# Channel sums of four layer norms, some on TensorE and later in its order, and the scale and bias of two norms on ScalarE

**Profiler page.** How to read it: one execution, slowest core, us unless ns; L and a number is a source line. 1 busy time by engine, 2 the same in 40 slices (tenths; PEclk the granted TensorE clock), 3 DMA queues, 4 the chain that set the end, 5 groups by cost and what they waited for, 6 DMA issues and landing times.

```text
span 2280.1 us, 29909 instructions
## 1 busy us (share of the span) xinstructions
PE 2174.9 (95%) x9988; PEld 1800.4 (79%) x9988; DVE 1793.4 (79%) x2860; ACT 1186.7 (52%) x1979; POOL 1107.0 (49%) x1067
## 2 busy tenths in 40 slices
PE   6678999999999999999999999999999999999997
PEld 3367888888887888888888888888888888888887
DVE  7688887887878788787879878787987878797522
ACT  5645545555545555555555555555555555455444
POOL 3844454455545445554545455544545454453433
PEclk9779999999999999999999999999999999999999
DMA  9734444343444434344444444444444444434435
GB/s 311 237 102 133 138 133 128 107 133 102 143 115 124 133 107 132 110 135 118 130 125 115 124 118 126 124 124 124 115 133 117 124 118 124 124 111 121 134 116 144
DMA packets 479851, 298.41 MB, mean 131 GB/s; under 512 B 71120, under 2 KB 472656, under 8 KB 479696
## 3 DMA queue, kind: packets, MB, share of 16 engines
q1 hardware_dynamic: 474992, 284.59, 42.9%
q10 hardware_dynamic: 4704, 11.87, 1.5%
HBM read 273.07 MB, written 23.07 MB: 130 GB/s over the span
## 4 chain that ended last, share of the span: by engine, by line
PE 61%; DVE 17%; POOL 11%; issue 6%; ACT 5%; DMA 0%; SPq 0%; POOLq 0%; DVEq 0%; ACTq 0%
PE wide L1842 38%; PE bank L1842 23%; POOL H L747 3%; POOL G L747 3%; DVE e L1502 2%; DVE gt L1635 2%; DVE kk L1590 2%; DVE G L1639 2%; DVE mw L1499 1%; ACT L914 1%; DVE sw L1510 1%; POOL hs L734 1%; POOL hs L753 1%; POOL hs L739 1%; DVE e L1520 1%
## 5 line engine op out<-in xcount | busy, mean ns | idle before, releaser
L747 POOL TENSOR_TENSOR G<-gt,G 128x512 fp32r<-128x512 f32 (+1 forms) x272 | 385.4, 1419 | 423.5 <-ACT gt L1083 370.5
L1842 PE MATMUL wide<-G,ring 128*128 128x512 f32 (+1 forms) x2176 | 529.1, 392 | 8.3 <-DVE G L1639 8.1
L1842 PE MATMUL wide<-H,ring 128*128 128x512 f32 (+1 forms) x2176 | 522.1, 391 | 2.3 <-ACT H L1080 2.3
L1842 PEld LDWEIGHTS wide<-G,ring 128*128 128x128 f32 x2176 | 391.3, 189 | 88.3 <-DVE G L1639 15.1
L1842 PEld LDWEIGHTS wide<-H,ring 128*128 128x128 f32 x2176 | 395.6, 190 | 78.0 <-ACT H L1080 3.0
L747 POOL TENSOR_TENSOR H<-gt,H 128x512 fp32r<-128x512 f32 (+1 forms) x136 | 184.9, 1373 | 257.0 <-ACT gt L1083 257.0
L1842 PE MATMUL wide<-hx,ring 128*128 128x512 f32 (+1 forms) x1088 | 262.7, 394 | 2.5 <-DVE hx L1625 1.4
L1842 PE MATMUL bank<-kk,wcs 128*128 128x256 f32 x1024 | 242.0, 379 | 2.3 <-DVE kk L1593 2.2
L1842 PE MATMUL bank<-xn,wcs 128*128 128x256 f32 x1024 | 241.7, 379 | 0.4 <-DMA wcs<-w_cs 0.4
L1842 PEld LDWEIGHTS wide<-hx,ring 128*128 128x128 f32 x1088 | 197.8, 191 | 47.3 <-DVE hx L1625 1.8
L914 ACT ACT_TABLE_LOAD x170 | 218.1, 1283 | 3.0
(11 more groups left out here) (251 smaller groups left out, 3436.4 us busy)
## 6 DMA issues: line engine op xcount, KB each, us to landing
ring<-wlo SPq DMA_DIRECT2D x680, 256.0 KB, 3.2
wcs<-w_cs SPq DMA_DIRECT2D x256, 256.0 KB, 4.3
wlo<-st_hi SPq DMA_DIRECT2D x20, 512.0 KB, 6.5
cin<-c_in SPq DMA_DIRECT2D x64, 128.0 KB, 3.5
st<-h ACTq DMA_DIRECT2D x16, 512.0 KB, 5.8
out<-hres SPq DMA_DIRECT2D x32, 256.0 KB, 3.5
tpq<-tg SPq DMA_DIRECT2D x4, 896.0 KB, 5.9
pq<-tpq SPq DMA_DIRECT2D x62, 52.0 KB, 2.6
```

The source lines that it names most:

```text
L747: eng.tensor_tensor(split_to(u, i, 1), gt[:, i % 2, 0:width(u)], split_to(u, i, 0), ALU.subtract).then_inc(*c_pool.step(f"l{i}"))
L1842: return eng.matmul(out_, w, x, start=start, stop=stop, **kws)
```

**Timings so far.**

| | us |
|---|---|
| median of 3 runs | 2281.32 (2281.05 to 2282.55) |
| profiled execution, its time / its span | 2281.82 / 2280.1 |
| TensorE busy | 2174.9 (95%) |
| VectorE busy | 1793.4 (79%) |
| ScalarE busy | 1186.7 (52%) |
| GpSimd busy | 1107.0 (49%) |
| TensorE busy in 0 to 200 us | 143.38 |
| TensorE busy in 200 to 2126 us (1926 us) | 1891.27 |
| TensorE busy in 2126 to 2280 us (154 us) | 140.28 |

**Task.**

```python
def _layernorm(x, g, b):
    m = jnp.mean(x, axis=-1, keepdims=True)
    v = jnp.mean(jnp.square(x - m), axis=-1, keepdims=True)
    return (x - m) * jax.lax.rsqrt(v + LN_EPS) * g + b
...
            kvr = _layernorm(x, g1, b1) @ W_tm                 # norm a
            ...
            y, new_state = _wkv(time_decay, time_first, k, v)
            x = x + r * y
            xp = jnp.concatenate([x[:, -1:], x[:, :-1]], axis=1)
            xn = _layernorm(x, g2, b2)                         # norm b
            kk = xn @ W_cm
            kk = kk * cmk4 + xp4 * (1.0 - cmk4)
            rr = jax.nn.sigmoid(xn * cmr + xp * (1.0 - cmr))
            vv = jnp.square(jax.nn.relu(kk)) @ W_cp
            x = x + rr * vv
...
    h = _L0_tok_ref(...)                                       # K = 2 Re(C V)
    h = _layernorm(h + _L0_attn_ref(h, ...), axis=-1)          # norm 3
    h = _layernorm(h + _L0_ffn_ref(h, ...), axis=-1)           # norm d
...
        h = jax.nn.silu(_tlin(x, w1_w, w1_s)) * _tlin(x, w2_w, w2_s)
        h = jax.nn.gelu(_tlin(h, h1_w, h1_s), approximate=False)
        h = jax.nn.gelu(_tlin(h, h2_w, h2_s), approximate=False)
        return _tlin(h, w3_w, w3_s)
```

**Patch.** The sums of the channel halves leave GpSimd for the chunks of the opening and the first unit (a below 4, b below 3) and for the last two chunks of norm d: TensorE accumulates two matmuls instead. For all chunks some statistics stand at other places in TensorE's order, and the last block of the first two k tiles stands behind the seven others of both. Scale and bias of norms a and b are two ScalarE activations instead of two VectorE operations, and the r input of the channel mix comes after them.

```diff
+A_SUM, B_SUM, D_SUM = 4, 3, CH - 2
...
# GpSimd, opening
-                a_sum(0, 0)
-                a_sum_sq(0, 0)
...
-                b_sum(0, 0)
-                a_sum(1, 1)
-                b_sum_sq(0, 0)
-                a_sum_sq(1, 1)
...
-                b_sum3(0, 0)
-                b_sum_sq3(0, 0)
# GpSimd, stages
+                A = a is not None and a >= A_SUM
+                B = b is not None and b >= B_SUM
+                D = d is not None and d < D_SUM
-                if b is not None:
+                if B:
                     b_sum(b, b % 2)
...
# ScalarE
+            def a_gain(n, p):
+                after(eng, a_vec, "xn", n)
+                for h in range(CT):
+                    eng.activation(xn[:, h], xn[:, h], ACT.Identity, bias=col("b1", h),
+                                   scale=col("g1", h)).then_inc(*a_act.step(f"xg{h}"))
+
+            def b_gain(n, p):
+                after(eng, b_vec, "xn", n)
+                for h in range(CT):
+                    eng.activation(xn2[:, h], xn2[:, h], ACT.Identity, bias=col("b2", h),
+                                   scale=col("g2", h)).then_inc(*b_act.step(f"xg{h}"))
...
             def b_sq(n, p):
                 after(eng, b_vec, "xc", n)
-                after(eng, b_pool, "sum_sq3", n - 1)
+                after(eng, b_pe, "var3", n - 1)
...
                 if j == 0 and a is not None:
                     a_prev(a, ap)
+                    a_gain(a, ap)
                 if C:
                     tables(GELU)
+                if j == 1 and b is not None:
+                    b_gain(b, bp)
                 if j == 0:
-                    gelu(1, 0, 1)
+                    gelu(1, 0)
+                    if b is not None:
+                        b_gain(b, bp)
+                    gelu(1, 1)
                 else:
                     gelu(2, 0, 1)
                     if a is not None:
                         a_prev(a, ap)
+                        a_gain(a, ap)
                     gelu(2, 2)
...
# VectorE (the same for xn2, g2 and b2 in b_norm)
-                after(eng, a_vec, "xn", n)
-                for h in range(CT):
-                    eng.tensor_scalar(xn[:, h], xn[:, h], col("g1", h), col("b1", h), ALU.mult,
-                                      ALU.add).then_inc(*a_vec.step(f"xg{h}"))
...
+            def b_r(n, p):
+                after(eng, b_act, "xg1", n)
                 for h in range(CT):
                     eng.scalar_tensor_tensor(rr[:, h], xn2[:, h], col("cmr", h), rr[:, h], ALU.mult,
                                              ALU.add).then_inc(*b_vec.step(f"r{h}"))
...
                     d_out(d, dp)
+                if B and j == 0:
+                    b_r(b, bp)
                 if j == 0:
                     v("s1")
                 if A and j == 1:
                     a_norm(a, ap)
                 if prev is not None:
                     b_newton3(prev, prev % 2)
+                if B and j == 1:
+                    b_r(b, bp)
...
# TensorE
-            def mean(x, stat=S_ST):
-                return mm(bank[stat][:, 0:TOK], mean_w[:], x, True, True)
-
-            def var(x, stat=S_ST):
-                return mm(bank[stat][:, TOK:2 * TOK], mean_w[:], x, True, True)
+            def stat(at, k, *xs):
+
+                out_ = bank[at][:, k * TOK:(k + 1) * TOK]
+                for i, x in enumerate(xs):
+                    last = mm(win1(out_) if len(x.shape) == 3 else out_, mean_w[:], x, i == 0, i == len(xs) - 1)
+                return last
...
             def a_mean(n, p):
-                after(eng, a_pool, "sum", n)
+                if n >= A_SUM:
+                    after(eng, as_pool, "sum", n - A_SUM)
+                    xs = [hs1]
+                else:
+                    after(eng, a_act, "x", n)
+                    xs = halves(xw[:, p])
...
-                    k(0, 0)
-                    k(1, 0)
+                    for blocks in (range(FT - 1), [FT - 1]):
+                        for m in range(2):
+                            if C:
+                                c_k(u, m, 0, lows, blocks)
                     k(0, 1)
...
                     k(5, 0, 1)
+                    k(6, 0)
                     mean3()
-                    k(6, 0, 1)
-                    var3()
+                    k(6, 1)
                     tok()
                 else:
                     k(7, 0)
-                    means()
+                    if prev is not None:
+                        b_var3(prev, prev % 2)
+                    if B:
+                        b_mean(b, bp)
                     k(7, 1)
+                    if A:
+                        a_mean(a, ap)
+                    if D:
+                        d_mean(d, dp)
                     h(0, 0)
-                    variances()
+                    if B:
+                        b_var(b, bp)
                     h(1, 0)
+                    if A:
+                        a_var(a, ap)
+                    h(0, 1)
                     if D:
                         d_var(d, dp)
-                    h(0, 1)
                     h(1, 1)
```

More of the change, by code:

```diff
@@ L336, in build @@
         o_act = Line(sem("o_act"), ["x", "sq", "rstd", "sig"])
-        a_pool = Line(sem("a_pool"), ["sum", "sum_sq", "d2"])
+        as_pool = Line(sem("as_pool"), ["sum", "sum_sq"])
+        bs_pool = Line(sem("bs_pool"), ["sum", "sum_sq"])
+        hs_pool = Line(sem("hs_pool"), ["sum3", "sum_sq3"])
+        a_pool = Line(sem("a_pool"), ["d2"])
         a_pe = Line(sem("a_pe"), ["tok0", "tok1", "mean", "var", "kvr1", "kvr2", "kvr0"])
         a_act = Line(sem("a_act"), ["x_slot", "x", "sq", "lnv", "rstd", "kp0", "kp1", "vp0", "vp1", "rp0", "rp1",
+                                    "xg0", "xg1",
                                     "thr", "d1", "d2", "lns", "ef1", "ef2", "thy0", "thy1"])
-        a_vec = Line(sem("a_vec"), ["xc", "nt", "nv", "ny", "xn", "xg0", "xg1", "v0", "v1", "r0", "r1", "k0", "k1",
+        a_vec = Line(sem("a_vec"), ["xc", "nt", "nv", "ny", "xn", "v0", "v1", "r0", "r1", "k0", "k1",
                                     "mc", "m", "d10", "d11", "sc", "s", "bb", "dl0", "dl1",
@@ L344, in build @@
         x_vec = Line(sem("x_vec"), ["y", "ry", "x1", "x1s"])
-        b_pool = Line(sem("b_pool"), ["sum", "sum_sq", "xx", "sum3", "sum_sq3"])
+        b_pool = Line(sem("b_pool"), ["xx"])
         b_pe = Line(sem("b_pe"), ["mean", "var", "cm0", "cm1", "cp0", "cm2", "cp1", "cm3", "cp2", "cp3",
                                   "mean3", "var3"])
-        b_act = Line(sem("b_act"), ["sq", "kp0", "kp1", "rp0", "rp1", "lnv", "rstd", "rr", "sq3"])
+        b_act = Line(sem("b_act"), ["sq", "kp0", "kp1", "rp0", "rp1", "lnv", "rstd", "xg0", "xg1", "rr", "sq3"])
         h_act = Line(sem("h_act"), ["lnv3", "rstd3"])
-        b_vec = Line(sem("b_vec"), ["xc", "nt", "nv", "ny", "xn", "xg0", "xg1", "r0", "r1"]
+        b_vec = Line(sem("b_vec"), ["xc", "nt", "nv", "ny", "xn", "r0", "r1"]
                      + [s for i in range(4) for s in (f"k{2*i}", f"k{2*i+1}", f"q{i}")]
@@ L699, in a_sum @@
                 eng.tensor_tensor(win1(hs1), cur(half(xw[:, p], 0)), cur(half(xw[:, p], 1)),
-                                  ALU.add).then_inc(*a_pool.step("sum"))
+                                  ALU.add).then_inc(*as_pool.step("sum"))
             def a_sum_sq(n, p):
@@ L704, in a_sum_sq @@
                 after(eng, a_pe, "mean", n)
-                eng.tensor_tensor(hs1, sq1[:, 0], sq1[:, 1], ALU.add).then_inc(*a_pool.step("sum_sq"))
+                eng.tensor_tensor(hs1, sq1[:, 0], sq1[:, 1], ALU.add).then_inc(*as_pool.step("sum_sq"))
             def a_d2(n, p):
@@ L717, in b_sum @@
                 eng.tensor_tensor(win1(hsB), cur(half(x1w[:, p], 0)), cur(half(x1w[:, p], 1)),
-                                  ALU.add).then_inc(*b_pool.step("sum"))
+                                  ALU.add).then_inc(*bs_pool.step("sum"))
             def b_sum_sq(n, p):
@@ L722, in b_sum_sq @@
                 after(eng, b_pe, "mean", n)
-                eng.tensor_tensor(hsB, sqB[:, 0], sqB[:, 1], ALU.add).then_inc(*b_pool.step("sum_sq"))
+                eng.tensor_tensor(hsB, sqB[:, 0], sqB[:, 1], ALU.add).then_inc(*bs_pool.step("sum_sq"))
             def b_xx(n, p):
@@ L733, in b_sum3 @@
                 after(eng, h_vec, "ny3", n - 1)
-                eng.tensor_tensor(hs3[:], x2[:, 0], x2[:, 1], ALU.add).then_inc(*b_pool.step("sum3"))
+                eng.tensor_tensor(hs3[:], x2[:, 0], x2[:, 1], ALU.add).then_inc(*hs_pool.step("sum3"))
             def b_sum_sq3(n, p):
@@ L738, in b_sum_sq3 @@
                 after(eng, b_pe, "mean3", n)
-                eng.tensor_tensor(hs3[:], sqB[:, 0], sqB[:, 1], ALU.add).then_inc(*b_pool.step("sum_sq3"))
+                eng.tensor_tensor(hs3[:], sqB[:, 0], sqB[:, 1], ALU.add).then_inc(*hs_pool.step("sum_sq3"))
             def c_low(u, i):
@@ L872, in lows @@
                             c_low(u, i)
```

(118 more changed lines are left out.)

**Outcome.** The edit cost 0.52% of the run time.

The changed kernel takes 2294.92 us (2289.59 to 2296.02, 5 runs) against 2281.32 us: the ratio is 1.0052, 95% interval 1.004 to 1.0064. It is 0.5% slower.

A forecast was written before the change was run, and what follows sets the result against it. The prediction took TensorE to bound the kernel where the change acts. It summed 2281.3 - 25 (waits) - 10 (opening) - 4 (end) + 5 (extra matmuls) = 2247 us, range 2234 to 2265.

The forecast's parts named there:

- 25 us back from waits: In the units, matmuls put ahead of late statistics and the last gate block save some 25 of 30.7 us of TensorE waits.
- the rest: What remains of the units' 30.7 us of TensorE waits after some 25 go; it returns as small new waits.
- 10 us from the opening: In the opening, TensorE reads the input directly and six further sums leave GpSimd's queue, saving 10 us.
- 4 us from the end: At the end, two exposed sums, one a wait of 1.77 us, give 3 to 4 us.
- 5 us for extra matmuls in the first unit: In the first unit, about a dozen extra statistic matmuls on busy TensorE, each at most 0.59 us, add 5 us.
- The three terms for the edges: Opening 10 us saved, end 4 us saved, extra statistic matmuls in the first unit 5 us added.
- Scale and bias on ScalarE, put at nothing: In the units, ScalarE has room for scale and bias; weights behind them wait at most briefly, so no term was added.
- The other side: Scale and bias block GELUs in ScalarE's queue; 2.5 us a unit loses 40 us, near 2287 us; slower by over 0.2%: 0.04.

**Why the prediction was wrong.**

The forecast was 2247 us (2234 to 2265) and faster; measured were 2294.92 us against 2281.32, outside the range and slower.

**Main cause.** The changed order of TensorE puts the mean of norm a behind the second part of k tile 7 (the last tile of the first hidden layer) in the second half of each unit. VectorE's centring waits for that mean, ScalarE's square for the centring, and behind the square in ScalarE's queue stands the last GELU of the first hidden layer, whose output TensorE needs as the eighth block of the next layer. TensorE then waits 1.56 us for it in the unit looked at, 24.8 us in all, where it waited 2.3 us before. With this one mean put back the kernel took 2275.83 us; with the mean left and that GELU put ahead of the square it took 2264.21 us, 18.7 us less than the kernel before beside it.

**The step that failed: 25 us back from waits.** The forecast counted what TensorE waits for at each statistic, took eight or seven matmuls put in front as slack, and let "the rest" come back as small new waits. The 30.7 us did go. What it did not follow is what hangs on a statistic that is read later. A matmul moved back in one queue moves its readers back, and in the readers' queues all that stands behind them. Three new waits of 24.8, 11.4 and 9.2 us followed, and the 15 units took 13.9 us more. Even with the GELU put ahead of the square, which ends the first of the three, the units took 13.3 us less than before (1935.8 against 1949.1), about half of the 25.

- 24.8 us: the GELU, as above.
- 11.4 us: GpSimd's first sum of norm b. With the mean of norm 3 put ahead of k tile 6 again, and the GELU ahead of the square, this wait was gone, and 7.4 us for norm 3's own sum were back. The lateness was handed from one sum to the next.
- 9.2 us: the seven k blocks ahead of the last gate block took away the 7.4 us of waiting for that block, but the next matmuls need norm a scaled, and that came hardly earlier: 8.1 us after TensorE's first matmul of the layer in the unit looked at, 8.2 before. With scale and bias back on VectorE TensorE still waited 10.1 us there. No kernel changed the place of these blocks alone, so this is read from the traces.

**10 us from the opening: wrong.** The forecast laid TensorE's wait of 9.82 us before the first mean of norm b to GpSimd's table work, since a GpSimd sum ended it, and let six further sums leave that queue (the change takes out eight in the opening, so seven besides this one). In the kernel before, the last copy that this sum reads and the sum itself are these:

```profile
start us, us, engine line op out<-in xcount [idle before <-releaser]
103.10 0.34 DVE L1560 COPY x1w<-x1w 128x64 f32<-128x64 f32 x1
...
104.65 0.74 POOL L717 TENSOR_TENSOR kk<-x1w 128x256 f32<-128x256 f32 x1
```

The copy ended at 103.44 us and the matmul started at 105.44: at most 2.0 of the 9.82 us were the queue's and the sum's. In the changed kernel the copy ends at 105.40 and the same matmul starts at 105.46, after a wait of 7.52 us for that copy. The first matmul of unit 0 even came later, at 158.1 to 160.0 us in the changed kernel and its six variants against 155.4 before. Unit 1 starts 2.4 us later than before, but the changed kernel and the three variants that keep its opening and move at most two steps of a unit spread from 268.4 to 272.8 us around the 270.4 of before, so no gain and no loss is shown there.

**4 us from the end: right.** From the start of unit 16 to the end it took 57.4 instead of 60.6 us.

**5 us for extra matmuls in the first unit: those of the opening were left out.** The opening has eight statistics of two matmuls now, and the forecast counted none of their extra matmuls. Six of them stand alone in TensorE's timeline, with idle time before each; each of the six takes 2.04 to 2.08 us instead of 1.19 to 1.22. With only the direct sums at the edges left of the change, TensorE's busy time before unit 0 rose from 104.4 to 110.7 us. What unit 0 has to pay is not seen: it took 107.8 us instead of 115.0, at a granted clock of 0.98 instead of 0.92.

The three terms for the edges add up to -9 us, and with only the edge sums left the kernel took 2275.25 us, 7.7 below the 2282.93 of the kernel before beside it. That the total came near is luck, since the term for the opening was wrong.

**Scale and bias on ScalarE, put at nothing: right with the old order alone.** With the old order the move changed the units by 1.4 us to the better and the whole time by 1.1 us to the worse, which is within the spread of the runs. With the new order it cost 2.6 us in the units: with scale and bias back on VectorE alone the kernel took 2287.45 us, 7.5 us less than with the whole change, and of the profiled 5.7 us 3.6 lie in the stretch before unit 1 with the spread just told.

**The other side.** The rival named was ScalarE's queue blocking the GELUs, and that is what happened, but the forecast gave a slower kernel 4% and laid the blocking to scale and bias. The blocker was the square that was there all along, delayed by TensorE's own new order.

**What to carry to other kernels.**

Before a matmul is moved back to hide a wait, follow its readers: list what stands behind each of them in its engine's order, and by how much the tightest of those has to spare. Here a GELU had started 0.3 us after its input was ready and taken 0.67 us, and its output was needed seven blocks of 0.25 us after that input. By these numbers it had about 0.7 us to spare (an estimate), and in the changed order it started 3.5 us after its input instead of 0.3. A wait of several microseconds is not owned by the operation that ended it: look up when that operation's own input was ready, and count only the time from there.

**What was not expected of the hardware.**

A scale and bias of 128x512 in two halves took ScalarE 1.08 or 1.09 us as a pair in the unit looked at (four pairs), while the four pairs of VectorE in a unit of the kernel before took from 0.74 to 2.51 us. Two rows of VectorE's timeline of the kernel before (start, length, as above) show the shortest and the longest:

```profile
1223.82 2.51 DVE L1577 TENSOR_SCALAR xn<-xn,prm 128x256 f32<-128x256 f32 x2
...
1275.61 0.74 DVE L1577 TENSOR_SCALAR xn<-xn,prm 128x256 f32<-128x256 f32 x2
```

The shortest is the only one of the four during which GpSimd was idle (it had nothing from 1272.76 to 1278.56 us); during the longest GpSimd ran this row:

```profile
1223.14 3.04 POOL L747 TENSOR_TENSOR H<-gt,H 128x512 fp32r<-128x512 f32 x2 [0.41 <-ACT gt L1083]
```

That GpSimd's work is what stretches the VectorE pairs was not tested.

At the start of unit 0 TensorE idles 2.86 us in the changed kernel with no releaser in the profile (in its six variants from 2.6 to 4.7 us); in the kernel before it idled 1.00 us there, for VectorE's operand. The last input, a VectorE subtraction, ended at 157.07 us and the matmul started at 158.81. A branch of the program lies just ahead of unit 0, in the kernel before too; that it is the reason was not tried.
